# An audio tower with a routed feed-forward layer: decay rows behind the x rows, ScalarE and GpSimd in another order

### What is the reference?

```python
h = relu(tanh(|v|) * sign(v) + bias)         # v: a convolution of 9 taps, scaled by the norm of its window
# state-space layer, on layernorm(h), 32 sequences of 248 tokens, 128 features
z, xBC, dt = split(hn @ in_proj_w)
x, B, C = split(silu(conv4(xBC) + conv_b))
dt = softplus(dt + dt_bias)
decay = exp(dt * -exp(A_log))                # 4 heads
state = decay * state + (dt * x) outer B     # a scan over the tokens
y = (state . C + D * x) * silu(z)
h += rmsnorm(y) * norm_w @ out_proj_w
# feed-forward layer, on layernorm(h): the best 2 of 16 experts for each token, a shared expert,
# and a dense layer behind them
moe = mix(experts) + shared
h += layernorm(h) + moe + dense(layernorm(moe))
```

### What does the change do?

On TensorE the transposition of the decays follows the transpositions of x, and so projection 2 as well. On ScalarE relu, the second and third Silu come directly behind the copy of hhT; the staging copies and the copy of the decays follow them. On GpSimd the bias is added before the decays' power is taken; the product dt * a_neg, which came before that power on GpSimd, is now done on VectorE at the end of `dt_rest`. The two indirect DMAs of the fourth group are parted by a gate. The plain decays are stored as soon as they are copied, without waiting for VectorE's running product, and each half's load waits for the stores of its own half alone.

```diff
                 def decays_out(b):
-                    sp.wait_ge(S.cum_ready, b + 1)
+                    sp.wait_ge(S.dect_copied, b + 1)
                     for n in range(2):
                         later(sp, db_here[n], 32 * (b - 1))
                     for n in range(2):
                         sp.dma_start(dec_rows_of[b % 2, n, 0:8, :], dec_st[b % 2][8 * n:8 * n + 8, 0, :])\
-                            .then_inc(S.dec_stored, 16)
+                            .then_inc(dec_stored[n], 16)
+                    sp.wait_ge(S.cum_ready, b + 1)
+                    for n in range(2):
                         sp.dma_start(dec_rows_of[b % 2, n, 8:12, :], dec_st[b % 2][8 * n + 4:8 * n + 8, 1, :])\
-                            .then_inc(S.dec_stored, 16)
+                            .then_inc(dec_stored[n], 16)
 
                 def decays_in(b):
-                    sp.wait_ge(S.dec_stored, 64 * (b + 1))
                     for n in range(2):
+                        sp.wait_ge(dec_stored[n], 32 * (b + 1))
                         later(sp, S.m_ready, 2 * (b - 1) + n + 1)
...
                 def windows(n):
...
                         pe.wait_ge(S.tanh_done, n)
+                        later(pe, S.dect_copied, n - 1)
...
-                    if b is not None: dec_rows(b, a); projection(b, 2, None); x_rows(b)
+                    if b is not None: projection(b, 2, None); x_rows(b); dec_rows(b, a)
...
                 def dec_copy(b):
                     act.wait_ge(S.dect_psum, b + 1)
-                    later(act, S.dec_stored, 64 * (b - 1))
+                    later(act, dec_stored[0], 32 * (b - 1))
+                    later(act, dec_stored[1], 32 * (b - 1))
...
-                    if d is not None: hhT_copy(d); stage(d)
-                    if b is not None: bc_silu(b)
+                    if d is not None: hhT_copy(d)
                     if a is not None: relu(a)
+                    if b is not None: silu(b, 1); bc_silu(b); silu(b, 2)
+                    if d is not None: stage(d)
                     if b is not None: dec_copy(b)
-                    if b is not None: silu(b, 1)
                     if c is not None: square(c, 0)
-                    if b is not None: silu(b, 2)
                     if d is not None: shared_silu(d)
...
-                link(pool, S.pool_link, last)
+                last.then_inc(S.a_ready, 1)
...
                 def decay_of(b):
                     pool.wait_ge(S.dt_ready, b + 1)
                     later(pool, S.dect_psum, b - 1)
-                    link(pool, S.pool_link, nc.gpsimd.tensor_tensor(
-                        dA, dt[b % 2], a_neg[:, :, :].rearrange("p j h -> p (j h)"), ALU.mult))
                     nc.gpsimd.tensor_tensor(dec[b % 2].rearrange("p j h -> p (j h)"), euler[0:CH, :], dA, ALU.pow)\
                         .then_inc(S.dec_ready, 1)
...
                     if v is not None and v < UNITS - 5: scatter(v, (2,))
+                    if a is not None: add_bias(a)
                     if b is not None: decay_of(b)
-                    if a is not None: add_bias(a)
                     if c is not None: gate(c, 0)
-                    if v is not None and v < UNITS - 5: scatter(v, (3,))
                     if a is not None: rstd_of(a)
+                    if v is not None and v < UNITS - 5: scatter(v, (3,), (0,))
                     if c is not None: gate(c, 1)
+                    if v is not None and v < UNITS - 5: scatter(v, (3,), (1,))
...
-                    V.scalar_tensor_tensor(dt[b % 2], uu, 0.0, tt, ALU.max, ALU.add)\
+                    own(V.scalar_tensor_tensor(dt[b % 2], uu, 0.0, tt, ALU.max, ALU.add))
+                    if b == 0:
+                        dve.wait_ge(S.a_ready, 1)
+                    V.tensor_tensor(dA, dt[b % 2], a_neg[:, :, :].rearrange("p j h -> p (j h)"), ALU.mult)\
                         .then_inc(S.dt_ready, 1)
```

More of the change, by code:

```diff
@@ L454, in audio_tower @@
                  "stats_ready rstd_ready hn_ready hnT_psum hnT_ready pd_ready dtu_ready ip_ready ip_used "
-                 "bc_psum bc_begun bc_used bct_ready nab_ready exp_ready dt_ready dec_ready px_ready xd_ready g_ready dect_psum dect_copied cum_ready dec_stored db_here0 db_here1 scan_done "
+                 "bc_psum bc_begun bc_used bct_ready nab_ready exp_ready dt_ready dec_ready px_ready xd_ready g_ready dect_psum dect_copied cum_ready dec_stored0 dec_stored1 db_here0 db_here1 scan_done "
                  "m_ready y_psum t_ready yg_ready sq_ready sq_summed po_ready pr_ready ms_ready rr_ready "
-                 "po_used dve_link pool_link "
+                 "po_used dve_link pool_link a_ready "
                  "spare_filled st_zeroed ve8_ready rs8_ready xst_ready hhT_psum hhT_ready lg_psum "
@@ L465, in audio_tower @@
         db_here = (S.db_here0, S.db_here1)
+        dec_stored = (S.dec_stored0, S.dec_stored1)
         scattered = [sem(f"scattered{q}") for q in range(NXS)]
@@ L1371, in rs8_of, with scatter @@
                         .then_inc(S.rs8_ready, 1)
-                def scatter(u, js):
+                def scatter(u, js, ks=(0, 1)):
                     g = group_of(u)
@@ L1380, in scatter @@
                     for j in js:
-                        for k in range(2):
+                        for k in ks:
                             col = 8 * (u - GROUPS[g][0]) + 2 * j + k
```

### What did one profiled run look like?

The page is one execution under the profiler, slowest core; times in us unless marked ns, Lnnn a source line. Parts: engine busy times, 40 slices in busy tenths (PEclk is TensorE's granted clock), DMA queues, the critical chain, the costliest instruction groups (busy, mean ns, idle before and its releaser), DMA issues.

```text
span 1004.6 us, 22015 instructions
## 1 busy us (share of the span) xinstructions
PE 884.3 (88%) x6084; PEld 763.7 (76%) x6085; DVE 705.7 (70%) x2051; ACT 505.6 (50%) x1291; POOL 632.8 (63%) x633
## 2 busy tenths in 40 slices
PE   3889999889888998899876479999999999579998
PEld 2667778668766877677664379999999999568887
DVE  4478888787777867787678455665665555599993
ACT  3444556545454445444532335555555555465663
POOL 5446557787778777886776776545555545366561
PEclk8779999999998989998896679999999999779999
DMA  8322222202321222112219512332222222224332
GB/s 179 96 70 72 70 71 81 76 27 86 86 76 51 62 86 76 49 54 76 76 58 296 175 51 81 84 85 67 68 64 56 62 68 61 60 81 120 95 100 52
DMA packets 77686, 82.90 MB, mean 83 GB/s; under 512 B 20832, under 2 KB 63131, under 8 KB 77616
## 3 DMA queue, kind: packets, MB, share of 16 engines
q1 hardware_dynamic: 69072, 65.69, 24.5%
q0 software_dynamic: 8544, 16.34, 5.0%
HBM read 59.24 MB, written 24.00 MB: 83 GB/s over the span
## 4 chain that ended last, share of the span: by engine, by line
PE 51%; POOL 19%; DVE 13%; issue 10%; ACT 3%; DMA 2%; SPq 1%; DVEq 0%; POOLq 0%; ACTq 0%
PE psum L986 13%; PE psum L971 13%; POOL x_slots L1383 5%; DVE arena L1881 4%; PE psum L873 4%; POOL arena L1331 3%; POOL arena L1359 3%; PE psum L891 3%; PE psum L668 3%; POOL rs L1366 2%; PE psum L669 2%; PE psum L670 2%; PE psum L777 2%; PE psum L816 2%; DVE arena L1886 2%
## 5 line engine op out<-in xcount | busy, mean ns | idle before, releaser
L1215 ACT ACTIVATE arena<-psum,arena 128x128 f32<-128x128 f32 x556 | 158.5, 368 | 128.9 <-PE psum L971 128.9
L1417 POOL DMA_INDIRECT y_tokens<-arena x139 | 139.5, 1004 | 129.3 <-DVE arena L1831 98.3
L971 PE MATMUL psum<-arena 128*128 128x128 f32 x1112 | 150.0, 279 | 6.0 <-DVE arena L1824 3.3
L986 PE MATMUL psum<-arena 128*128 x1112 | 154.2, 282 | 0.4 <-DVE arena L1831 0.4
L1383 POOL DMA_INDIRECT x_slots<-arena,idx x128 | 131.7, 1029 | 33.0 <-issue 32.7
L971 PEld LDWEIGHTS psum<-arena 128*128 128x128 f32 x1112 | 137.9, 195 | 7.0 <-issue 4.0
L986 PEld LDWEIGHTS psum<-arena 128*128 128x128 f32 x1112 | 136.5, 193 | 5.7 <-issue 0.8
L1818 DVE COPY arena<-arena 128x644 f32 x139 | 78.0, 561 | 73.0 <-issue 57.8
L1824 DVE TENSOR_SCALAR arena<-psum,lng,lnb 128x128 f32<-128x128 f32 x139 | 56.9, 409 | 41.4 <-PE psum L980 40.7
L1526 DVE TENSOR_TENSOR_SCAN arena<-arena 124x992 f32<-124x992 f32 x32 | 70.9, 2216 | 4.1 <-DMA arena<-dec_rows_of 4.0
L1353 POOL TENSOR_TENSOR arena<-arena 128x496 f32<-128x496 f32 x32 | 39.5, 1235 | 50.5 <-DVE arena L1555 50.5
(11 more groups left out here) (283 smaller groups left out, 2209.1 us busy)
## 6 DMA issues: line engine op xcount, KB each, us to landing
arena<-dec_rows_of SPq DMA_DIRECT2D x32, 651.0 KB
arena<-x_slots SPq DMA_DIRECT2D x139, 64.5 KB
arena<-y_tokens SPq DMA_DIRECT2D x16, 448.0 KB
arena<-in_x SPq DMA_DIRECT2D x16, 256.0 KB, 2.9
out_tokens<-arena SPq DMA_DIRECT2D x16, 224.0 KB
arena<-dec_rows_of SPq DMA_DIRECT2D x32, 69.8 KB
y_tokens<-arena POOLq DMA_INDIRECT x139
x_slots<-zero_src SPq DMA_DIRECT2D x33, 64.5 KB, 3.3
```

The lines of the kernel that those rows point to most:

```text
L971: last = nc.tensor.matmul(psum[:, 2 + b.q % 2, k * 128:(k + 1) * 128], w1_blk[b.q % 4][:, k * 128:(k + 1) * 128], hT[b.q % 2], start=True, ...
L986: last = nc.tensor.matmul(psum[:, 4 + c.q % 2, 0:F], EHT[c.q % 2][:, k * 128:(k + 1) * 128], w2[:, ds(at + k * F, F)], start=(k == 0), sto ...
L1215: last = nc.scalar.activation(EHT[t.q % 2][:, k * 128:(k + 1) * 128], psum[:, 2 + t.q % 2, k * 128:(k + 1) * 128], ACT.Silu, bias=w1_blk[t ...
L1417: nc.gpsimd.indirect_dma_start(out=y_tokens, out_offset=bass.IndirectOffsetOnAxis(ap=xb[t.q][:, F:F + 1].bitcast(i32), axis=0), in_=YO[t.q ...
```

### How long did it take before?

| | |
|---|---|
| time, median of 3 runs | 1006.86 us (1005.67 to 1007.0) |
| profiled execution, its own time | 1006.43 us |
| its span | 1004.6 us |
| mean granted TensorE clock | 0.925 of full speed |
| PE busy | 884.3 us (88%) |
| DVE busy | 705.7 us (70%) |
| POOL busy | 632.8 us (63%) |
| ACT busy | 505.6 us (50%) |
| chain that ended last, by engine | PE 51%, POOL 19%, DVE 13%, issue 10% |

### Did it help?

Change in run time: -4.9%.

The changed kernel takes 956.77 us (median of 4 runs, 955.3 to 957.71) against 1006.49 us before (4 runs), a ratio of 0.9505 with a 95% interval of 0.9489 to 0.9522.

What follows compares the result with a forecast made beforehand. The prediction took GpSimd's chain to bound the steps with scatters, and TensorE the steps before them. It counted 3.6 us for each of 10 steps, 1006.9 - 36 = 971 us, with a range of 957 to 990 us.

Steps and rivals of the forecast that it cites:

- the loop runs through GpSimd, the bias and the second Silu to TensorE: Steps with scatters: GpSimd's chain passes bias, relu, copy of the decays, second Silu and TensorE's transpositions; a step lasts 32.86 us.
- the power would then run beside TensorE's transpositions: Steps with scatters: the decays' power, 2.93 us on GpSimd, leaves the chain and overlaps TensorE's transpositions.
- the loop would fall to about 28.5 us: Steps with scatters: 32.86 - 4.34 = 28.5 us, where TensorE's own 28.3 us nearly meets it.
- the sum for one pipeline step: Each of 10 steps with scatters: 3.6 us counted as gained, after some loss to new waits; 36 us in all.
- 4.34 us for the path: GpSimd, in front of the bias: product and decays' power hold it up by 251.88 - 247.54 = 4.34 us.
- 0.7 us for new waits: Steps with scatters: some of the 4.34 us expected lost to new waits, so 3.6 us counted.
- TensorE's lower clock: TensorE in steps with scatters: clock 0.95, so the same work takes longer; no gain was counted for it.
- the product was worth 1.34 us of the loop: GpSimd, in front of the bias: the product takes 1.34 us of the chain, and moving it costs VectorE little.
- GpSimd would keep 24.7 us of work a step: GpSimd in steps with scatters: 26.03 - 1.34 = 24.7 us of work left after the product moves.
- the bound drawn from it: GpSimd in steps with scatters: with 24.7 us of work it does not bind below 28 us.
- the decays' way through DRAM: Strongest opposing case: the decays' store and load end every step, 1 us later in 16 steps, 1023 us; chance of slower 0.04.

### Why was the prediction right in its mechanism and wrong in its size?

The main cause. In the ten pipeline steps in which GpSimd scatters, the decays' power stood in front of the bias on GpSimd and, by way of the copy of the decays, in front of the second Silu on ScalarE. TensorE waited for that Silu, and after the wait its clock was low. With the power out of that path a step takes 28.41 us, not 33.19 us, and ten steps hold 47.8 us of the 50.3 us by which the spans differ. With the bias alone put back behind the power the kernel took 995.71 us; with ScalarE's and TensorE's orders alone put back it took 1005.91 us; the changed kernel takes 956.77 us and the one before 1006.49 us. So neither order is enough by itself.

That the loop runs through GpSimd, the bias and the second Silu to TensorE, and that the power can leave this way: right. From the end of the scatters to that Silu it was 6.74 us before and is 3.22 us after, and TensorE's wait for it, 21.1 us in the ten steps before, is gone. That the power would then run beside TensorE's transpositions is right in part: the transposition of the decays still waits for it, up to 0.6 us in five of the ten steps.

That the loop would fall to about 28.5 us, where TensorE's own 28.3 us nearly meets it: right in the number. A step is 28.41 us (before, the one step that the prediction read took 32.86 us, the mean of ten 33.19 us). That TensorE alone sets this pace is not shown. In the ten steps TensorE is busy for 274.8 of 284.1 us, but GpSimd is as full: it is busy for 253.6 us, stands idle for another 19.1 us in short gaps in front of its indirect DMAs, without a wait that the profile shows, and waits for other engines for 9.0 us. At least 60% of the chain of waits from 225 to 340 us lies on GpSimd. No run parts the two engines.

The step of the prediction that failed is the sum for one pipeline step. It took 4.34 us for the path, less some 0.7 us for new waits, and so counted 3.6 us; TensorE's lower clock was said to make the same work take longer, but had no term. For the path the count was right: 3.5 us left it, since the bias grew by 1.1 us and so gave back what the count had set aside for losses. But the whole step became 33.19 - 28.41 = 4.78 us shorter. Behind the second Silu it became another 1.0 us shorter, with the granted clock of the ten steps at 1.00 and not 0.93: the shared expert's first products on TensorE took 2.4 to 3.5 us in the ten steps before and take 1.83 us in each after. The last 0.2 us lie between the root and the end of the scatters. Ten steps at 4.78 us make 47.8 of the measured 49.7 us.

What the clock is worth by itself was measured: with nothing changed but idle products that keep TensorE at work while it waits, the kernel before took 986.69 us, 19.6 us less, at a granted clock of 1.00 in these steps. That is 2.0 us a step. Path and clock together, 3.5 and 2.0 us, offered more than the 4.78 us that came; what took the difference is not shown, but the wait for the power, and GpSimd and TensorE both nearly full, leave little room. The two shares are not independent, since a shorter wait also keeps the clock up: with the bias alone behind the power again, TensorE waited 2.67 us for the Silu, its clock over the ten steps was 0.95, and 38.9 us were lost.

In the kernel before, the granted clock was 1.00 in 10 us in which TensorE worked without a gap, and 0.57 over the 4 us that followed a stretch of 3 us in which it worked 0.95 us; the page of the profile counts 1.00 as full speed. The Trainium skill, TensorE: Matmul & The Clock Gate, Part 1, states that the clock has two levels, 1.2 and 2.4 GHz, and that idleness lowers it and activity raises it again; the trace agrees, with a granted clock of 1.00 or about 0.50, read 1 us at a time.

That the product was worth 1.34 us of the loop: wrong. With it back on GpSimd the kernel took 958.84 us, and its interval overlaps that of the change. It took 0.21 us there; the rest of the 1.34 us fell together with VectorE's scan, at whose end the product ended, and the bias, now first in its place, grew from 1.27 to 2.38 us.

That GpSimd would keep 24.7 us of work a step: nearly right, 253.56 / 10 = 25.4 us. But the bound drawn from it left out the gaps in front of the indirect DMAs, 1.9 us a step: with them it is 27.3 us, and near the step's 28.41 us.

That the decays' way through DRAM might end each step and bring 1023 us: it did not come. With the stores and loads as before the kernel took 956.06 us.

Not shown is what the parting of the fourth group's indirect DMAs adds, and which of ScalarE's and TensorE's orders would do without the other: no run put one of these back by itself.

### What carries over to other kernels?

Where a wait of TensorE is followed by slower products, price a shorter wait twice: the wait itself and the stretch behind it at the full clock; here the clock alone, with the wait left as it was, was worth 19.6 us, beside 49.7 us for the whole change. The two prices do not simply add: 3.5 us of path and 2.0 us of clock brought 4.78 us a step. Before an engine is called free, add the gaps between its instructions to its busy time. Before a short instruction is moved off a busy engine, see whether its duration holds a wait for another engine, which its successor can inherit. When an operation is to leave a loop, follow it through each engine's fixed order, since one copy left in front of the released work holds everything back.

### What was not expected of the hardware?

Each of the larger GpSimd instructions with operands in SBUF that started during VectorE's scan (124 x 992, 2.21 us) in these traces was drawn out to the scan's end or past it. The product took 1.34 us and ended with the scan (248.88 and 248.87 us), against 0.21 us elsewhere; the bias took 2.38 us and ended 1.1 us after the scan's end, against 1.27 us alone; the power took 4.26 us and ended 2.73 us after it, against 2.93 us alone. The reciprocal root that opens a step (124 x 4) started 0.17 us into another such scan in the kernel before and took 2.88 us, where a power of the same size elsewhere in that step took 1.11 us; after the change it takes 2.4 to 2.9 us, so this loss still stands in the loop. The profile shows no wait, only a longer instruction. The Trainium skill, SBUF — State Buffer, section "SBUF: two separate sides", says that VectorE and GpSimd share a pair of ports, which whichever starts first holds for its whole instruction, a VectorE instruction with two inputs in SBUF too where the GpSimd one reads SBUF. The four cases here agree with it; no run changed the scan itself.

Keeping TensorE at work with products that nobody reads made the kernel 2.0% faster while 12 of them per step ended no later than the wait, and 0.1% faster when 24 overran it.
